# Attention operands in two 64-partition halves, with one shift row each, in a four-block transformer kernel

## The chip, the cores and the metric

The kernel runs on the 8 cores of one Trainium2 chip, two cores to each of the four sequences; a core computes all 512 tokens of its sequence where the next block needs them, and the 256 output tokens that it owns in the last block. The metric is the device time of the slowest core in microseconds (us). The times come from repeated executions; the trace comes from one profiled execution and is read on its slowest core, core 0. Engines: PE is TensorE (PEld its weight loads), DVE is VectorE, ACT is ScalarE, POOL is GpSimd, SP is SyncE, which here only issues DMAs.

## The reference

Four blocks of width 256, each an attention and an MLP of width 1024 with residuals, norms and conditioning. Block 0 has one head of 256. Blocks 1 to 3 have 16 heads of 16 values over 512 keys:

```
x = film/adaLN blocks:  x + gate * (softmax(q k^T / sqrt(16)) v) @ w_o ;  x + gate * mlp(norm(x))
block 3:  scores = q k^T / 4 - torus_dist * torus_scale[head];  masked keys -> -1e30
```

The products for q, k, v and the MLP are formed to float32 accuracy from parts: a value is a rounded `hi` plus a remainder `lo`, and a product is hi*hi + hi*lo + lo*hi.

## The kernel before

**Rings.** For blocks 1 to 3 the q and k of a head lie as columns in `q_ring` (128 partitions x 2 chunks of tokens x 16 heads x 256 tokens) and `k_ring` (128 x 16 heads x 512 tokens). Rows 0 to 47 of a head hold its parts: in `k_ring` hi, lo, hi, in `q_ring` hi, hi, lo, 16 rows each, so that one matmul over 128 partitions gives the sum of the three products. The rows come from `stage`, where ACT (`round_part`) and DVE (`split_part`) write them, by DMAs that SP issues: `load_k` and `load_q`, three DMAs each for a chunk of 256 tokens (`head_parts` is the source). A DMA of this kind has 256 KB in runs of 1 KB.

**Selector rows.** Rows 64 to 67 of `q_ring` (`SHIFT`) hold the negated maxima of the four heads of a group, and rows 64 to 67 of `k_ring` a 1 for the head's own and 0 for the others. So a matmul over 128 partitions gives the score less its maximum. The other rows up to 127 are zero. They come from a DRAM scratch `sel_rows`, copied there once from an input (672 KB) and loaded at the start of block 1 into rows 48 to 127 of `k_ring` (2560 KB); `q_ring` is cleared by a memset of POOL, which stands in its queue between the last step of block 0's second norm and `gate_rows`.

**Blocks 1 and 2: the loop.** `attention(l)` goes in steps; every engine walks the same list of steps in its own queue. A step has a *peak* (`peak`: untransposed scores, two matmuls of 256 columns, or from unit 32 on one of 512), whose maximum DVE takes (`peak_max`, banks 0, 1, 5 of PSUM); then, 8 steps later in the list, the *turned scores* (`turned_scores`, two matmuls of 256 columns, banks 2 and 3), of which ACT takes the exponential (`exp`); and every second step four `values` matmuls into 32-column tiles (each is listed twice in the profile, since float32 goes in two passes). Every fourth pair of steps holds a group: `turn_shift` turns the maxima, ACT copies them (`keep_shift`), SP spreads them into `q_ring` (`spread_shift`, one DMA of 16 KB), and `turn_denominators`, `spread_reciprocals` and `proj_part` follow one in each pair. There are 64 units a block, so the steps from 52 on have turned scores and values alone. 12 of the peaks go ahead of the loop (`early_peaks`), with fill-in matmuls (`keep_warm`).

```
for s in range(STEPS):
    if EARLY + s < U:
        peak(l, EARLY + s)
    u = s - LEAD
    if 0 <= u < U:
        turned_scores(l, u)
    u -= LAGV
    if u >= 0 and u % 2 == 1:
        values(l, u // GU, u % GU // 2)
```

**Block 3.** `attention3` has per unit one matmul of scores (`scores3`, 512 columns), the minimum and addition on DVE (`max3`), the exponential on ACT (`exp3`), four transposes on PE (`turn3`), a copy on ACT or DVE (`copy3`), and for every 8 units a stretch of `values3`. The q parts are loaded by ACT's own DMA queue (`load_q3`); the mask bias is a row of `k_ring`.

Of the kernel before, what the change touches and what calls it, by code (L numbers as in the profile page):

```python
# [26 lines left out]
P = 128  # L27
# [19 lines left out]
SHIFT = 2 * Q4  # L47
MASK_BIG = 2.0 ** 100
# [76 lines left out]
def blocks_kernel(nc, x_in, cond_in, ada_w, ada_b, vecs, rows_in, gate_rows_in, gain_rows_in, wqkv, wo0, wo, w1, w2, dist_in,  # L125
                  tscale, mask, sel, identity, out):
    sel_scr = nc.dram_tensor("sel_rows", (P - KR + GH, GH * N), F32, kind="Internal").ap()
    mask_scr = nc.dram_tensor("mask_bias", (1, N), F32, kind="Internal").ap()

    with ExitStack() as ctx:  # L130
# [14 lines left out]
        def sem(name):  # L145
# [19 lines left out]
        q_ring = sb("q_ring", [P, 2, H, NC], F32R)  # L165
        ada_rest = sb_at(q_ring_at, "ada_rest", [P, DT, P * (NADA - ADA_TILES[0])])
        k_ring_at = top[0]
        k_ring = sb("k_ring", [P, H, N], F32R)
        ada_first = sb_at(k_ring_at, "ada_first", [P, DT, P * ADA_TILES[0]])
        probs0 = sb_at(k_ring_at + 8 * KB, "probs0", [P, NT, N])  # L170
        probsT0 = sb_at(k_ring_at + 16 * KB, "probsT0", [P, NT, N])
        ada_rows = sb_at(k_ring_at + 24 * KB, "ada_rows", [P, 2, N])
        gain_rows = sb_at(k_ring_at + 28 * KB, "gain_rows", [P, 3, D])
# [5 lines left out]
                   sb_at(q_ring_at + 16 * KB, "probsT3_1", [P, GH, NT, NC])]  # L179
# [58 lines left out]
                 "consts_set q_cleared cond_cleared cond_formed ada_summed ada_kept ada_turned ada_biased gates_summed gates_linked gates_set gates_ready "  # L238
# [40 lines left out]
        def head_parts(at, c):  # L279

            return stage[:, at, :, toks(c)].bitcast(F32)
# [33 lines left out]
        def _(sp):  # L315
# [16 lines left out]
            sp.dma_start(sel_scr, sel).then_inc(S["sel_kept"], 16)  # L332
# [20 lines left out]
            def load_k(l, c):  # L353
                for r, part, ready in ((0, 0, "k_rounded"), (2, 0, "k_rounded"), (1, 1, "k_split")):
                    sp.wait_ge(S[ready], seq(l, c))
                    sp.dma_start(k_ring[HD * r:HD * (r + 1), :, toks(c)].bitcast(F32), head_parts(2 + part, c)).then_inc(k_loaded[c], 16)

            def load_q(l, c):
                for r, part, ready in ((0, 0, "q_rounded"), (1, 0, "q_rounded"), (2, 1, "q_split")):
                    sp.wait_ge(S[ready], seq(l, c))  # L360
                    sp.dma_start(q_ring[HD * r:HD * (r + 1), c, :, :].bitcast(F32), head_parts(part, c)).then_inc(q_loaded[c], 16)
# [203 lines left out]
        def _(pe):  # L565
# [163 lines left out]
            def turned_scores(l, u):  # L729
                gg, kt, pair = u // GU, u % GU // 2, u % 2  # L730
                c = gg // G
                if u == 0:

                    pe.wait_ge(q_loaded[1], 48 * l)
# [993 lines left out]
```

## Time and profile before

| | |
|---|---|
| median of 3 runs | 500.3 us (499.54 to 500.99) |
| span of the profiled execution, slowest core | 496.1 us |
| spans of the other cores | 490.1 to 493.0 us |
| busy share of the span | PE 77%, PEld 61%, DVE 61%, ACT 44%, POOL 27% |

A time of its own for the profiled execution is not given apart from its span; the median of the runs lies 4.2 us above the span of its slowest core. The span runs from the first to the last instruction. Busy shares are unions of the recorded instructions. Ends of matmuls are modelled, so distances between starts are the better measure of PE.

### The profile page before, as it was taken

What the parts mean: (1) busy time and instruction counts of PE and PEld (TensorE: products, weight loads), DVE (VectorE), ACT (ScalarE), POOL (GpSimd) and SP (SyncE); (2) the same over time, 40 slices, a digit from 0 to 9 for tenths busy, and PEclk for the clock granted to TensorE, in tenths of its full rate; (3) what the DMA queues carried; (4) which work ended last, traced back from release to release, by engine and by line L of the source; (5) the groups of instructions that cost most, each with busy time, mean ns of one, the idle gap of its engine ahead of it and who ended that gap; (6) DMA issues with size and microseconds to landing.
All of it is one profiled execution on the core that took longest, in us unless ns stands there. A gap on an engine that the chain in (4) does not pass through costs nothing. (4 is left out here: it accounts for less than half of the span.)

```text
span 496.1 us, 7221 instructions; the slowest of 8 cores (490.1 to 496.1 us)
## 1 busy us (share of the span) xinstructions
PE 383.9 (77%) x2758; PEld 302.3 (61%) x2758; DVE 301.0 (61%) x611; ACT 217.3 (44%) x454; POOL 134.4 (27%) x85
## 2 busy tenths in 40 slices
PE   6478977954587999798938488998889825867867
PEld 5476766954565666477928365665578823545557
DVE  1993378634578666537527667675457624997352
ACT  3263233410045566654603054657544313975433
POOL 0790265100015301604011037005232102744010
PEclk9888989996969899899988678999899975979899
DMA  7895000791764200000190932200000399000000
GB/s 192 263 341 180 2 1 1 183 134 23 94 124 155 81 2 4 3 4 8 29 100 20 108 131 86 67 3 6 0 10 1 41 117 244 3 1 0 1 0 22
DMA packets 14222, 34.54 MB, mean 70 GB/s; under 512 B 1626, under 2 KB 10459, under 8 KB 12444
## 3 DMA queue, kind: packets, MB, share of 16 engines
q1 hardware_dynamic: 13372, 33.29, 30.7%
q10 hardware_dynamic: 816, 0.79, 1.5%
q8 instruction: 22, 0.36, 0.3%
q14 instruction: 12, 0.10, 0.1%
HBM read 24.90 MB, written 0.95 MB: 52 GB/s over the span
## 5 line engine op out<-in xcount | busy, mean ns | idle before, releaser
L1076 ACT ACTIVATE probsT<-ps 128x512 f32<-128x512 f32 x128 | 70.2, 595 | 46.7 <-PE ps L741 46.2
L433 POOL TENSOR_TENSOR rstd<-veps,neg_half 128x2 f32<-128x2 f32 x15 | 11.0, 734 | 198.6 <-DVE veps L1304 164.0
L1414 DVE TENSOR_REDUCE neg_part<-ps 128x2 f32<-128x512 f32 x64 | 41.0, 685 | 37.5 <-PE ps L694 37.5
L741 PE MATMUL ps<-q_ring,k_ring 128*128 128x256 f32 x256 | 55.3, 311 | 3.5 <-DMA q_ring<-shift 3.5
L694 PE MATMUL ps<-k_ring,q_ring 128*128 128x256 f32 x128 | 30.9, 371 | 31.4 <-DMA q_ring<-stage 10.7
L1421 DVE TENSOR_REDUCE neg_max<-ps 128x1 f32<-128x512 f32 x64 | 42.4, 686 | 20.5 <-PE ps L702 20.5
L741 PEld LDWEIGHTS ps<-q_ring,k_ring 128*128 128x128 f32 x256 | 46.9, 208 | 11.9 <-ACT probsT L1076 4.2
L1543 DVE TENSOR_TENSOR hid_lo<-hid,hid_hi 128x256 fp32r<-128x256 f32 x56 | 33.0, 596 | 26.2 <-ACT hid_hi L1138 26.2
L694 PEld LDWEIGHTS ps<-k_ring,q_ring 128*128 128x128 f32 x128 | 24.3, 254 | 37.5 <-issue 20.2
L1137 ACT ACTIVATE hid<-ps,vec 128x256 f32<-128x256 f32 x56 | 26.5, 473 | 44.7 <-PE ps L908 44.7
L1015 ACT ACTIVATE h_hi<-hf 128x256 fp32r<-128x256 f32 x30 | 12.5, 417 | 73.4 <-DVE hf L1324 72.9
L754 PE MATMUL ps<-probsT,v_aug 128*32 128x256 f32 x512 | 42.3, 406 | 0.7 <-ACT shift L1069 0.7
L919 PE MATMUL ps<-w_hi,hid_hi 128*128 128x256 f32 x112 | 33.3, 298 | 8.4 <-DVE hid_lo L1543 8.3
L455 POOL TENSOR_TENSOR w_lo<-w,w_hi 128x512 fp32r<-128x512 f32 (+1 forms) x14 | 38.0, 2711 | 1.1
L908 PE MATMUL ps<-h_hi,w_hi 128*128 128x256 f32 x112 | 34.4, 307 | 2.9 <-ACT hid_hi L1138 2.0
L1105 ACT ACTIVATE probs<-probs,neg_max 128x512 f32<-128x512 f32 x32 | 23.0, 720 | 26.3 <-DVE neg_max L1494 26.3
L1494 DVE CUSTOM_DVE_ANT_0 probs<-dist_h,ps 128x512 f32<-128x512 f32 x32 | 21.4, 677 | 20.2 <-PE ps L839 20.2
L702 PE MATMUL ps<-k_ring,q_ring 128*128 128x512 f32 x64 | 30.2, 471 | 4.0 <-DVE neg_max L1421 4.0
L919 PE MATMUL ps<-w_lo,hid_hi 128*128 128x256 f32 x112 | 32.1, 287 | 0.0
L919 PE MATMUL ps<-w_hi,hid_lo 128*128 128x256 f32 x112 | 32.0, 286 | 0.0
L908 PE MATMUL ps<-h_lo,w_hi 128*128 128x256 f32 x112 | 31.9, 285 | 0.0
L908 PE MATMUL ps<-h_hi,w_lo 128*128 128x256 f32 x112 | 31.8, 284 | 0.0
(163 smaller groups left out, 948.7 us busy)
## 6 DMA issues: line engine op xcount, KB each, us to landing
w<-in_w SPq DMA_DIRECT2D x8, 1024.0 KB, 10.0
k_ring<-stage SPq DMA_DIRECT2D x18, 256.0 KB, 7.0
ada_rest<-in_ada_w SPq DMA_DIRECT2D x1, 3584.0 KB, 30.6
w_qkv<-in_wqkv SPq DMA_DIRECT2D x4, 768.0 KB, 7.6
q_ring<-stage SPq DMA_DIRECT2D x12, 256.0 KB, 11.3
k_ring<-sel_rows SPq DMA_DIRECT2D x1, 2560.0 KB
w_o<-in_wo SPq DMA_DIRECT2D x3, 512.0 KB, 3.4
rows<-in_rows SPq DMA_DIRECT2D x1, 1152.0 KB, 18.4
```

Of the source, the lines that this page charges most:

```text
L455: last = TT(lo, w, hi, ALU.subtract)
L694: last = mm(ps[:, bank, NC * j:NC * (j + 1)], q_ring[:, 0, i, P * qt:P * (qt + 1)], k_ring[:, i, toks(half)], start=True, stop=True)
L702: mm(ps[:, bank, :], q_ring[:, 1, i, P * qt:P * (qt + 1)], k_ring[:, i, :], start=True, stop=True).then_inc(S["peak_ready"], 1)
L741: last = mm(ps[:, TS[u % 2], NC * j:NC * (j + 1)], k_ring[:, i, P * kt:P * (kt + 1)], q_ring[:, c, i, :], start=True, stop=True)
L754: last = mm(ps[Q4 * j:Q4 * (j + 1), OB, 0:NC], v_aug[:, kt, gg % G * GH + j, :], probsT[:, (u + j // 2) % PT, NC * (j % 2):NC * (j % 2 + 1 ...
L908: last = mm(ps[:, PK[f % 2], 0:NC], w[:, t, P * f:P * (f + 1)], a[:, c, t, :], start=(k == 0), stop=(k == len(terms) - 1))
L919: last = mm(ps[:, MLP_BANK[c], D * i:D * (i + 1)], a[:, f % RING, tok], w[:, f, :], start=(f == 0 and k == 0 and i == 0), stop=(f == FT - ...
L1076: A(probsT[:, u % PT, :], ps[:, TS[u % 2], :], ACT.Exp).then_inc(S["exp_done"], 1)
L1137: A(hid[:, f % RING, :], ps[:, PK[f % 2], 0:NC], GELU[l], bias=b).then_inc(S["hid_ready"], 1)
L1414: V.tensor_reduce(neg_part[:, half, g, qt, 2 * pair:2 * (pair + 1)], ps[:, bank, :].rearrange("p (j n) -> p j n", j=2), AX.X, ALU.max, neg ...
L1421: V.tensor_reduce(neg_max[:, gg, qt, j:j + 1], ps[:, bank, :], AX.X, ALU.max, negate=True).then_inc(S["max_done"], 1)
L1543: TT(hid_lo[:, f % RING, :], hid[:, f % RING, :], hid_hi[:, f % RING, :], ALU.subtract).then_inc(S["hid_split"], 1)
```

## The change

The parts of heads go in two halves of 64 partitions. `stage` holds the 256 columns of q or k as 2 x 128 rows; tile 0 goes to partitions 0 to 47 and tile 1 to 64 to 111, so `q_ring` and `k_ring` have 8 places instead of 16, each with a head in either half, and half the bytes. Partition 48 of a half (112 in the other) is its shift row: the negated maximum of that one head in `q_ring`, ones in `k_ring`. The peaks' matmuls read 48 partitions, the turned scores' 49. In a step of the loop the peaks take one half (`m % 2`, `e % 2`) and the turned scores the other (`(u + 1) % 2`), and they change sides with every step. Each DMA of parts becomes two of half the size, the DMA of a shift two of 2 KB. `sel_rows`, the zero rows, the 2560 KB load, the reload of zero rows at block 2 and POOL's memset of `q_ring` are gone; a scratch of one row of ones (16 KB a half) is left. In block 3 the shift row of `q_ring` holds ones and that of `k_ring` the mask bias, in both halves. `ada_rest` and `gain_rows`, which lay over the rings, have places of their own, and the arrays that lay over `k_ring` in block 0 lie over `q_ring` and `k_ring` as they now are.

```diff
-    sel_scr = nc.dram_tensor("sel_rows", (P - KR + GH, GH * N), F32, kind="Internal").ap()
+    one_row = nc.dram_tensor("one_row", (1, GH * N), F32, kind="Internal").ap()
...
-        q_ring = sb("q_ring", [P, 2, H, NC], F32R)
+        q_ring = sb("q_ring", [P, 2, HS, NC], F32R)
...
+        def head_parts(at, r, c):
+            return stage[:, at, r, toks(c)].bitcast(F32)
+        def ring_rows(r, n):
+            return slice(HALF_P * r, HALF_P * r + n)
...
             def load_k(l, c):
-                for r, part, ready in ((0, 0, "k_rounded"), (2, 0, "k_rounded"), (1, 1, "k_split")):
+                for n, part, ready in ((0, 0, "k_rounded"), (2, 0, "k_rounded"), (1, 1, "k_split")):
                     sp.wait_ge(S[ready], seq(l, c))
-                    sp.dma_start(k_ring[HD * r:HD * (r + 1), :, toks(c)].bitcast(F32), head_parts(2 + part, c)).then_inc(k_loaded[c], 16)
+                    for r in range(2):
+                        at = HALF_P * r + HD * n
+                        sp.dma_start(k_ring[at:at + HD, :, toks(c)].bitcast(F32), head_parts(2 + part, r, c)).then_inc(k_loaded[c], 16)
...
             def spread_shift(l, gg):
-                sp.dma_start(q_ring[SHIFT:SHIFT + GH, c, GH * g:GH * (g + 1), :].bitcast(F32),
-                             shift[SHIFT:SHIFT + GH, :].bitcast(F32).unsqueeze(1).broadcast_to([GH, GH, NC])).then_inc(S["shift_set"], 16)
+                for r in range(2):
+                    at = HALF_P * r + KR
+                    sp.dma_start(q_ring[at:at + 1, c, 2 * g:2 * (g + 1), :].bitcast(F32),
+                                 shift[SHIFT + r:SHIFT + GH:2, :].bitcast(F32)).then_inc(S["shift_set"], 16)
...
-                    sp.dma_start(k_ring[KR:P, :, :].bitcast(F32).rearrange("r (g j) n -> r g (j n)", g=G),
-                                 sel_scr[0:P - KR, :].unsqueeze(1).broadcast_to([P - KR, G, GH * N])).then_inc(S["sel_loaded"], 16)
-                    sp.wait_ge(S["q_cleared"], 1)
+                    for r in range(2):
+                        at = HALF_P * r + KR
+                        sp.dma_start(k_ring[at:at + 1, :, :].bitcast(F32), one_row.unsqueeze(1).broadcast_to([1, HS // GH, GH * N])).then_inc(S["sel_loaded"], 16)
...
-            pool.wait_ge(S["ada_summed"], 2)
-            nc.gpsimd.memset(q_ring[:].bitcast(F32), 0.0).then_inc(S["q_cleared"], 1)
...
-                        last = mm(ps[:, bank, NC * j:NC * (j + 1)], q_ring[:, 0, i, P * qt:P * (qt + 1)], k_ring[:, i, toks(half)],
+                        last = mm(ps[:, bank, NC * j:NC * (j + 1)], q_ring[rows_r, 0, i, P * qt:P * (qt + 1)], k_ring[rows_r, i, toks(half)],
...
-                    gg, j, qt = p // GU, p % GU // CT, p % CT
-                    i = gg % G * GH + j
-                    mm(ps[:, bank, :], q_ring[:, 1, i, P * qt:P * (qt + 1)], k_ring[:, i, :], start=True, stop=True).then_inc(S["peak_ready"], 1)
+                    gg, e = p // GU, p % GU
+                    r, qt, i = e % 2, e // 2 % 2, gg % G * 2 + e // 4
+                    mm(ps[:, bank, :], q_ring[ring_rows(r, KR), 1, i, P * qt:P * (qt + 1)], k_ring[ring_rows(r, KR), i, :],
+                       start=True, stop=True).then_inc(S["peak_ready"], 1)
...
-                gg, kt, pair = u // GU, u % GU // 2, u % 2
+                gg, kt, r = u // GU, u % GU // 2, (u + 1) % 2
+                c, rows_r = gg // G, ring_rows(r, KR + 1)
-                    last = mm(ps[:, TS[u % 2], NC * j:NC * (j + 1)], k_ring[:, i, P * kt:P * (kt + 1)],
-                              q_ring[:, c, i, :], start=True, stop=True)
+                    last = mm(ps[:, TS[u % 2], NC * j:NC * (j + 1)], k_ring[rows_r, i, P * kt:P * (kt + 1)],
+                              q_ring[rows_r, c, i, :], start=True, stop=True)
...
-                mm(ps[:, PK[u % len(PK)], :], q_ring[:, 0, i, P * qt:P * (qt + 1)], k_ring[:, i, :],
+                rows_r = ring_rows(i % 2, KR + 1)
+                mm(ps[:, PK[u % len(PK)], :], q_ring[rows_r, 0, i // 2, P * qt:P * (qt + 1)], k_ring[rows_r, i // 2, :],
```

**The order of instructions.** SP's queue at block 2, before: the zero rows, the parts of both chunks, then the first shift and the load of the projection's weights.

```order
L388 DMA q_ring<-sel_rows 4x8x1024
L356 DMA k_ring<-stage 16x16x256 x3
L361 DMA q_ring<-stage 16x16x256 x3
L356 DMA k_ring<-stage 16x16x256 x3
L361 DMA q_ring<-stage 16x16x256 x3
L367 DMA q_ring<-shift 4x4x256
L342 DMA w_o<-in_wo 128x1024
```

And in the changed kernel, at the same place:

```order
L364 DMA k_ring<-stage 16x8x256 x6
L371 DMA q_ring<-stage 16x8x256 x6
L364 DMA k_ring<-stage 16x8x256 x6
L371 DMA q_ring<-stage 16x8x256 x6
L379 DMA q_ring<-shift 1x2x256 x2
L348 DMA w_o<-in_wo 128x1024
```

The load of zero rows is gone, each DMA of parts is two of half its size, and the shift is two DMAs of two runs.

PE's queue in block 1, one pair of steps with its values and the turning of denominators, in the changed kernel (L705 is the peak, L745 the turned scores, L758 the values, L770 `turn_denominators`):

```order
L705 MATMUL ps<-k_ring,q_ring 128x512
L745 MATMUL ps<-q_ring,k_ring 128x256 x2
L705 MATMUL ps<-k_ring,q_ring 128x512
L745 MATMUL ps<-q_ring,k_ring 128x256 x2
L758 MATMUL ps<-probsT,v_aug 32x256 x4
L770 MATMUL ps<-ident,va 128x128 x2
L705 MATMUL ps<-k_ring,q_ring 128x512
```

The rows and their order are those of before, where the lines are L702, L741, L754 and L766. The program counts 2249 matmuls in both kernels; what differs is the tile of the array that each takes. Between neighbours in PE's queue the kind of tile (128 rows x 128 columns, 128 x 32, 64 x 128, 32 x 128) changes 154 times before and 262 times in the changed kernel: 26 times more in block 1, 26 more in block 2 and 56 more in block 3. Of the 26, 12 stand in the loop at steps 20 to 51 (behind each `turn_denominators`, `spread_reciprocals` and `proj_part`), 8 in its steps from 52 on and 6 ahead of it.

## Rows read from the trace of the kernel before

**Rows 1.** Page head: span of the profiled execution
```profile
span 496.1 us, 7221 instructions; the slowest of 8 cores (490.1 to 496.1 us)
```

**Rows 2.** Timeline of PE in block 1 at full clock: start, us, what
```profile
167.51 0.50 PE L702 MATMUL ps<-k_ring,q_ring 128*128 128x512 f32 x1
...
168.08 0.40 PE L702 MATMUL ps<-k_ring,q_ring 128*128 128x512 f32 x1
168.31 0.40 PE L741 MATMUL ps<-q_ring,k_ring 128*128 128x256 f32 x2
...
171.30 0.48 PE L702 MATMUL ps<-k_ring,q_ring 128*128 128x512 f32 x1
...
173.77 0.58 PE L702 MATMUL ps<-k_ring,q_ring 128*128 128x512 f32 x1
...
175.99 0.50 PE L702 MATMUL ps<-k_ring,q_ring 128*128 128x512 f32 x1
```

**Rows 3.** Stretches: us, then busy PE, PEld, DVE, ACT, POOL, clock, DMA share, GB/s
```profile
143.00:212.00 69.00, 62.55 (x492) 41.73 (x496) 45.38 (x77) 40.34 (x79) 23.14 (x9) 0.93 0.15 50
...
165.00:176.00 11.00, 11.00 (x90) 7.45 (x89) 7.19 (x13) 6.19 (x12) 1.93 (x1) 1.00 0.21 74
414.70:464.00 49.30, 39.19 (x253) 25.36 (x254) 42.18 (x96) 35.06 (x86) 23.07 (x23) 0.83 0.11 46
```

**Rows 4.** Timeline of DVE, two peaks' maxima in a row
```profile
168.04 1.29 DVE L1421 TENSOR_REDUCE neg_max<-ps 128x1 f32<-128x512 f32 x2 [0.84 <-PE ps L702]
```

**Rows 5.** Timeline of PE in block 3: four transposes in a row, and one
```profile
432.74 0.60 PE L847 MATMUL ps<-ident,probs 128*128 128x128 f32 x4
...
433.42 0.27 PE L847 MATMUL ps<-ident,probs 128*128 128x128 f32 x1
```

**Rows 6.** Timeline in block 0: from a matmul on 128 rows to one on 32
```profile
75.75 0.28 PE L919 MATMUL ps<-w_hi,hid_lo 128*128 128x256 f32 x1
75.96 0.29 PEld L593 LDWEIGHTS ps<-ada_rows,ones 32*128 32x128 f32 x2
```

**Rows 7.** Timeline of PE in block 1: two peaks of 2 x 256, a pair of steps apart
```profile
150.71 0.50 PE L694 MATMUL ps<-k_ring,q_ring 128*128 128x256 f32 x2
...
152.42 0.51 PE L694 MATMUL ps<-k_ring,q_ring 128*128 128x256 f32 x2
```

**Rows 8.** Timeline of PE late in block 1: turned scores and values alone
```profile
196.94 0.64 PE L754 MATMUL ps<-probsT,v_aug 128*32 128x256 f32 x8
...
198.39 0.42 PE L754 MATMUL ps<-probsT,v_aug 128*32 128x256 f32 x4
```

**Rows 9.** Timeline in block 0: POOL's memset, DVE under it, PE's wait
```profile
71.58 6.93 POOL L514 MEMSET q_ring<- 128x8192 f32 x1
74.11 4.43 DVE L1253 TENSOR_SCALAR par<-ada 128x2 f32<-128x2 f32 x1
...
80.05 0.69 PE L593 MATMUL ps<-ada_rows,ones 32*128 32x256 f32 x2 [1.77 <-DVE gates L1280]
```

**Rows 10.** Timelines of SP and PE at the start of blocks 1 and 2
```profile
98.43 2.01 SPq L356 DMA_DIRECT2D k_ring<-stage  x3
117.26 0.98 PE L694 MATMUL ps<-k_ring,q_ring 128*128 128x256 f32 x3 [10.73 <-DMA q_ring<-stage]
...
244.87 1.96 SPq L356 DMA_DIRECT2D k_ring<-stage  x3
260.23 0.98 PE L694 MATMUL ps<-k_ring,q_ring 128*128 128x256 f32 x3 [8.27 <-issue]
```

**Rows 11.** Timelines of SP and PE at the first shift of block 2
```profile
284.71 0.69 SPq L367 DMA_DIRECT2D q_ring<-shift  x1
287.36 0.76 PE L741 MATMUL ps<-q_ring,k_ring 128*128 128x256 f32 x2 [1.50 <-DMA q_ring<-shift]
```

**Rows 12.** Timeline of PE in block 1 at half clock
```profile
161.32 0.70 PE L702 MATMUL ps<-k_ring,q_ring 128*128 128x512 f32 x1
165.29 0.58 PE L702 MATMUL ps<-k_ring,q_ring 128*128 128x512 f32 x1
```

More of the change, by code:

```diff
@@ L47 @@
 SHIFT = 2 * Q4
+HALF_P = P // 2
+HS = H // 2
 MASK_BIG = 2.0 ** 100
@@ L164, in blocks_kernel @@
         q_ring_at = top[0]
-        q_ring = sb("q_ring", [P, 2, H, NC], F32R)
[L166 to L173, printed above, removed]
+        q_ring = sb("q_ring", [P, 2, HS, NC], F32R)
+        k_ring = sb("k_ring", [P, HS, N], F32R)
+        ada_first = sb_at(q_ring_at, "ada_first", [P, DT, P * ADA_TILES[0]])
+        probs0 = sb_at(q_ring_at + 8 * KB, "probs0", [P, NT, N])
+        probsT0 = sb_at(q_ring_at + 16 * KB, "probsT0", [P, NT, N])
+        ada_rows = sb_at(q_ring_at + 24 * KB, "ada_rows", [P, 2, N])
+        aux_at = top[0]
+        ada_rest = sb("ada_rest", [P, DT, P * (NADA - ADA_TILES[0])])
+        gain_rows = sb("gain_rows", [P, 3, D])
         v_aug = sb("v_aug", [P, NT, H, Q4])
@@ L1042, in round_q, with load_q3 @@
                     round_part(l, c, q32, 0, Q_BANK[c], "q", HEAD_SCALE if l == 1 else -HEAD_SCALE)
-            def load_q3(part, rows, ready):
+            def load_q3(part, parts, ready):
                 act.wait_ge(S[ready], seq(LAST, 0))
-                for r in rows:
-                    act.dma_start(q_ring[HD * r:HD * (r + 1), 0, :, :].bitcast(F32), head_parts(part, 0)).then_inc(q_loaded[0], 16)
+                for n in parts:
+                    for r in range(2):
+                        at = HALF_P * r + HD * n
+                        act.dma_start(q_ring[at:at + HD, 0, :, :].bitcast(F32), head_parts(part, r, 0)).then_inc(q_loaded[0], 16)
             def exp0(i):
@@ L1412, in peak_max @@
                     half, m = HALVES_ORDER[p]
-                    g, pair, qt = m // GM, m % GM // CT, m % CT
-                    V.tensor_reduce(neg_part[:, half, g, qt, 2 * pair:2 * (pair + 1)], ps[:, bank, :].rearrange("p (j n) -> p j n", j=2),
+                    g, r, qt = m // GM, m % 2, m % GM // 2
+                    V.tensor_reduce(neg_part[:, half, g, qt, r:GH:2], ps[:, bank, :].rearrange("p (j n) -> p j n", j=2),
                                     AX.X, ALU.max, negate=True).then_inc(S["max_done"], 1)
```

72 lines of the change are left out of this document (33 added, 39 removed).

## The prediction

> **What bounds the kernel now.** I read the page head first: the sum below is made against a span of 496.1 us [rows 1], and the median of the runs, 500.3, lies 4.2 above it. I carry that over, so a change of the span is a change of the time. Then the stretches. In block 1 at full clock PE is busy for the whole of 11 us, DVE for 7.19, ACT for 6.19 [rows 3]. The timeline of PE says the same by starts: from a peak of 512 columns to the turned scores behind it (two of 256) are 0.24 us, and a group of eight steps goes from 167.51 to 175.99, 8.48 us, with no idle row in it [rows 2]. DVE waits for PE before its maxima [rows 4]. So the loops of blocks 1 and 2 are bound by the order and rate of PE. In block 3 PE is busy 39.19 of 49.30 us and DVE 42.18 [rows 3]: DVE leads there, with PE and ACT close behind. Ahead of the loops PE waits for transfers: 10.73 us at the start of block 1 [rows 10].
>
> **1. Memset.** POOL clears `q_ring` from 71.58 to 78.51. A DVE operation on 128 x 2 elements begins at 74.11 and takes 4.43, to 78.54, the end of the memset; PE then idles 1.77 for DVE's gates [rows 9]. Without the memset DVE is some 4 us earlier and this idle time goes: **-1.8**. POOL's gate rows, which stand behind the memset, need DVE's gates anyway.
>
> **2. Selector load.** From SP's first ring DMA to PE's first peak block 1 takes 117.26 - 98.43 = 18.8 us, block 2 260.23 - 244.87 = 15.4 [rows 10]. The difference is the 2560 KB load issued ahead of the first, which still occupies the DMA engines. It goes: **-3.4**. The copy of 672 KB at the start and the zero rows of block 2 lie beside other work, with nobody waiting near them: 0. Their cover, the loads of block 0 and its last MLP, stays.
>
> **3. Twice the DMAs.** The six ring DMAs of a chunk become twelve, with the same bytes in the same 1 KB runs. SP issues three in 2.01 us [rows 10], 0.67 each, so twelve take 8.0 of the 15.4: the transfers still set the end, 0. From below, the landing follows the issue: 8.0 plus the 2.65 from a shift's issue to PE's start [rows 11] is 10.7 in place of 15.4, 4.7 less for each of two starts. From above, six more completions at an issue's 0.67, had they to follow one another, are +4.0 a start. The bytes are the same, which is nearest to the trace, so 0; both ends go into the range. In block 3 ACT issues six q DMAs instead of three, 2 us more, under a backlog of transfers: 0. The first shift of a block is waited for, 2.65 from issue to use [rows 11]; a second DMA behind it adds one issue, 0.67, in both blocks: **+1.3**. The later shifts have five steps of lead, over 4 us, and stay hidden.
>
> **4. The loop, steps 20 to 51.** Four groups a block. The peak (0.24) and the turned scores (0.24) now use disjoint rows of the array. What the trace has of tiles working together is the values: eight records of 256 columns in 0.64 [rows 8], where eight one after another at 0.12 would take 0.95. Those are column tiles; no row shows two row tiles together. The bounds: full overlap saves 0.24 a step, none saves 0. I take full overlap, by the nearest row. Because the sides swap with each step, the next peak follows the turned scores on their side, and the next turned scores run beside it, so the gain holds from step to step. Eight steps: -1.9 a group.
>
> In the opposite direction go changes of tile. From a matmul on 128 rows that starts at 75.75 to the next weight load, on 32 rows, at 75.96 there are 0.21 us [rows 6]. The matmul's 256 columns take 0.12 of it, so 0.09 pass with neither; and the load is now bare. Four transposes in a row take 0.60 and one alone 0.27 [rows 5], so loads of 128 columns follow at (0.60 - 0.27) / 3 = 0.11. One change costs about 0.20. A group has three more of them: +0.6. Net -1.3 a group, eight groups: **-10.4**. A group then takes 7.2 us; DVE needs 7.19/11.00 of 8.48 = 5.5 and ACT 4.8 [rows 3], so PE still leads and nothing caps the gain.
>
> TensorE: Matmul & The Clock Gate of the Trainium skill, in Part 3 (Packing small matmuls), lets small matmuls in different row groups run at once; by it this term is the one taken, by the trace's silence alone it could be the +4.8 of rival B.
>
> **5. Steps 13 to 19.** Peaks are 2 x 256 columns and the values have begun: a pair of steps takes 152.42 - 150.71 = 1.71 [rows 7]. Overlap would save 0.48 of it, but DVE's two maxima take 1.29 [rows 4], so 0.4. Steps before 13 have no values and are already DVE's. Seven pairs over two blocks: **-2.8**.
>
> **6. Steps from 52 on.** Without peaks nothing overlaps. A pair takes 198.39 - 196.94 = 1.45 [rows 8], and eight new changes of tile a block stand there at 0.20: at most +3.2, at least 0. PE is the engine whose order sets the pair, so near the upper end: **+2.4**. The six ahead of each loop lie mostly under DVE's norm and maxima: between 0 and 2.4, **+0.8**.
>
> **7. Block 3.** Scores on 49 rows alternate with transposes on 128: 56 new changes, 11.2 us of PE work, and nothing overlaps. PE has 49.30 - 39.19 = 10.1 us free [rows 3], but not where it stands in the cycle that runs from a copy over transpose and scores back. Between 0 and 11.2; nearer to 0, since the free time is almost as long: **+3.0**.
>
> **Sum:** -1.8 - 3.4 + 1.3 - 10.4 - 2.8 + 2.4 + 0.8 + 3.0 = -10.9; 500.3 - 10.9 = **489.4**. This case, with terms 3, 6 and 7 off by half of their ways, spans about 484 to 495.
>
> **Rivals.**
>
> *A. Weight loads stay in one line.* Matmuls overlap, but the loads of 128 columns follow one another at 0.11, whatever half they are for. A step with a 512 peak has three, 0.33 instead of 0.24 at full overlap; one with two 256 peaks four, 0.44 of today's 0.48. Then term 4 is 8 x (0.6 - 8 x 0.14) = -4.2 and term 5 -0.4: 489.4 + 6.2 + 2.4 = 498.0. For it: the matmul of a transpose has 128 columns, 0.06, and still they start a load's 0.11 apart [rows 5]. Against it: the eight values, each with a load of its own, start under 0.08 apart [rows 8]. The same page, in its section LDWEIGHTS, has the time of a load go by its columns and not by its rows, so 48 rows would cost what 128 do. Chance 0.20.
>
> *B. Row tiles do not run together* (slower). One matmul streams at a time, as now, and the changes of tile come on top. The place is the step of the loops in blocks 1 and 2. Term 4 turns into 24 x 0.20 = +4.8, term 5 into 0: 489.4 + 15.2 + 2.8 = 507.4. The other terms are -5.2 and +7.5, so the kernel is slower as soon as terms 4 and 5 fall short of -2.3: with less than some four tenths of the 0.24 hidden. For it: no two row tiles meet in this trace. Against it: the column tiles do run together. Chance 0.18.
>
> *C. The clock.* Half clock stretches the same work: a pair with a projection takes 165.29 - 161.32 = 3.97 [rows 12] against 173.77 - 171.30 = 2.47 at full clock [rows 2]. The granted clock was 0.93 over block 1's loop, where PE is dense, and 0.83 in block 3, where it is not [rows 3]. If the loops of blocks 1 and 2 (about 137 us) fell to 0.83 as well, 0.1 x 2 of them, 27 us, would newly run at half clock; at 2.47/3.97 of the speed that loses 10.3: 499.7, about no change. For it: a product now fills 48 of 128 rows. Against it: PE's stream stays nearly gapless in term 4. Chance 0.15.
>
> *D. Transfers follow their issue,* the lower end of term 3, by half or more: 480 to 485. For it: more, smaller DMAs spread over the queues; against it: the bytes are the same. Chance 0.05; the main case keeps 0.42.
>
> **Numbers.** 484 to 508 takes in most of the main case, A, C, the lower half of what B can be and a bit of D: about 8 in 10. 0.3% (1.5 us) is about what a measurement of this kernel can tell from none. Faster by more: main 0.42, A 0.12, D 0.05, C 0.04, together 0.63. Within: A 0.06, C 0.05, 0.11. Slower: B 0.18, C 0.06, A 0.02, 0.26.
>
> **What would show it.** In the profile after: a group of eight steps in block 1 at full clock near 7.2 us (A 7.9, B 9.1); peak and turned scores of one step starting together instead of 0.24 apart; DVE's 4.43 operation gone, and the 1.77 before the gate matmul; 15.4 from first ring DMA to first peak in both blocks; the first turned scores 3.3 after their shift's issue; block 3's matmuls of scores from first to last some 3 us longer than 49.3; a granted clock of 0.9 or more in the loops. The prediction is wrong if the group stays at 8.5 or more, or if the clock falls in the loops.

## The result, and the profile after

The changed kernel takes 500.9 us (median of 20 runs, 499.29 to 515.91), the kernel before 498.4 (median of 20 runs, which hold the three shown above). The ratio is 1.0047, with a 95% interval of 1.0029 to 1.0065: slower by half a per cent, where 489.4 was forecast. In a few runs, such as the one of 515.91, the cores of one die were granted a lower clock; every ratio here leaves those runs out, and each is taken to runs of the kernel before that were measured beside.

The page head, the lines of the clock and the DMA engines in 40 slices, and two costly groups, of the changed kernel:

```profile
span 498.6 us, 7269 instructions; the slowest of 8 cores (492.8 to 498.6 us)
PEclk9887989996759999699958557998799955588899
DMA  7992000090932200000627432000000792000000
L745 PE MATMUL ps<-q_ring,k_ring 49*128 49x256 f32 x256 | 54.9, 370 | 3.9 <-DMA q_ring<-shift 3.5
L697 PE MATMUL ps<-k_ring,q_ring 48*128 48x256 f32 x128 | 30.2, 435 | 24.6 <-issue 12.8
```

Mean granted clock of the slowest core, before and after (the lists of cores):

```profile
core 0: 496.1 us, clock 0.904
```
```profile
core 5: 498.6 us, clock 0.843
```

The clock is lower by 0.06 over the whole span. To see where time went, I cut each of the eight cores at the same starts and took medians (in brackets the granted clock):

| stretch | before | after | |
|---|---|---|---|
| start to first peak of block 1 | 116.6 | 110.2 | -6.4 |
| first peak to first turned scores, block 1 | 26.6 | 25.4 | -1.2 |
| block 1, steps 8 to 19 | 11.2 (0.85) | 13.2 (0.50) | +2.0 |
| block 1, steps 20 to 51 | 34.2 (1.00) | 34.6 (0.94) | +0.4 |
| block 1, steps from 52 on | 20.3 (0.92) | 21.0 (0.82) | +0.7 |
| block 2, steps 8 to 19 | 11.4 (0.85) | 13.2 (0.50) | +1.8 |
| block 2, steps 20 to 51 | 35.2 (0.98) | 33.4 (0.98) | -1.8 |
| block 2, steps from 52 on | 20.9 (0.88) | 20.9 (0.85) | 0 |
| first to last scores of block 3 | 47.5 (0.84) | 56.5 (0.69) | +9.0 |

(Steps 8 to 19 run from the first turned scores to the first peak of 512 columns, steps 20 to 51 to the last one. What is left, between the blocks, is within 1 us each.) Nearly all of the gain is ahead of the first loop; from the first turned scores on the two loops together take 3.1 us more, and block 3 took back more than the start brought.

Windows of block 1's loop: first the kernel before, core 0, steps 8 to 19 and 20 to 51; then the changed kernel, core 5, the three stretches and block 3's scores. The columns are those of [rows 3], which has block 3 before as 39.19 busy us of PE in 49.30, at 0.83:

```profile
143.40:154.60 11.20, 11.20 (x87) 8.23 (x87) 7.67 (x13) 7.00 (x13) 4.59 (x3) 0.85 0.32 116
154.60:191.40 36.80, 34.15 (x259) 22.92 (x259) 26.40 (x44) 19.55 (x38) 8.75 (x2) 0.95 0.16 53
```

```profile
138.40:151.20 12.80, 12.73 (x88) 7.64 (x88) 8.74 (x14) 6.89 (x13) 6.33 (x3) 0.52 0.38 123
151.20:184.80 33.60, 28.43 (x258) 16.19 (x259) 24.57 (x43) 19.45 (x38) 7.00 (x2) 1.00 0.17 57
184.80:206.00 21.20, 18.05 (x148) 9.20 (x144) 10.72 (x22) 13.69 (x27) 9.79 (x5) 0.82 0.00 1
409.40:466.00 56.60, 51.99 (x250) 28.52 (x250) 42.62 (x95) 35.79 (x86) 23.14 (x23) 0.69 0.10 40
```

In steps 20 to 51 PE is busy 28.43 of 33.60 us after the change: 5.2 us of idle time, where core 0 before had 2.65 in 36.80. In the last row it is busy 51.99 of 56.60, at a clock of 0.69: there PE has become the bound.

A group of eight steps of block 1, timeline of the changed kernel (PE, and DVE in its second pair):

```profile
160.74 0.50 PE L705 MATMUL ps<-k_ring,q_ring 48*128 48x512 f32 x1
160.75 0.62 PE L745 MATMUL ps<-q_ring,k_ring 49*128 49x256 f32 x3
...
161.84 0.64 PE L758 MATMUL ps<-probsT,v_aug 128*32 128x256 f32 x8 [0.35 <-ACT shift L1076]
...
162.78 0.50 PE L705 MATMUL ps<-k_ring,q_ring 48*128 48x512 f32 x1
...
163.32 0.69 DVE L1429 TENSOR_REDUCE neg_max<-ps 128x1 f32<-128x512 f32 x1 [0.75 <-PE ps L705]
...
163.93 0.20 DVE L1441 RECIPROCAL rec<-ps 128x8 f32<-128x8 f32 x1
164.16 0.29 DVE L1443 COPY rec_x<-rec 128x256 f32<-128x256 f32 x1
...
164.50 0.44 PE L777 MATMUL ps<-ident,rec_x 128*128 128x128 f32 x2 [0.42 <-DVE rec_x L1443]
164.87 0.50 PE L705 MATMUL ps<-k_ring,q_ring 48*128 48x512 f32 x1
...
166.48 1.13 PE L805 MATMUL ps<-w_o,va 128*128 128x256 f32 x4 [0.30 <-DVE va L1455]
167.54 0.50 PE L705 MATMUL ps<-k_ring,q_ring 48*128 48x512 f32 x1
...
169.22 0.50 PE L705 MATMUL ps<-k_ring,q_ring 48*128 48x512 f32 x1
```

Peak and turned scores start 0.01 us apart where they were 0.24 apart [rows 2]: the halves do run together. Yet the group goes from 160.74 to 169.22, 8.48 us, to the hundredth what it took before. Its pairs are 2.04, 2.09, 2.67 and 1.68; in [rows 2] the third pair (171.30 to 173.77) is 2.47 and the fourth 2.22. Only the fourth became shorter. Each of the other three now has an idle time in brackets, behind ACT or DVE.

**First theory.** Two causes that my sum had not: chains over DVE and ACT that PE's own work had just covered, and a clock that falls because a matmul fills fewer rows (with tile changes as the rival cause).

### The profile page after: what moved, and what is told of

Read it like the earlier page. It is cut to its first block and busy times, and to the rows that moved or that the text cites. A ratio compares the mean times of both kernels' runs of the same rounds, so it can differ in the third digit from the quotient of the medians.

```text
span 498.6 us, 7269 instructions; the slowest of 8 cores (492.8 to 498.6 us)
## 1 busy us (share of the span) xinstructions
PE 401.1 (80%) x2758; PEld 292.4 (59%) x2758; DVE 295.8 (59%) x611; ACT 217.8 (44%) x454; POOL 127.6 (26%) x84
## 5 line engine op out<-in xcount | busy, mean ns | idle before, releaser
L745 PE MATMUL ps<-q_ring,k_ring 49*128 49x256 f32 x256 | 54.9, 370 | 3.9 <-DMA q_ring<-shift 3.5
L758 PE MATMUL ps<-probsT,v_aug 128*32 128x256 f32 x512 | 49.6, 469 | 3.6 <-ACT shift L1076 3.6
L697 PE MATMUL ps<-k_ring,q_ring 48*128 48x256 f32 x128 | 30.2, 435 | 24.6 <-issue 12.8
L745 PEld LDWEIGHTS ps<-q_ring,k_ring 49*128 49x128 f32 x256 | 37.3, 231 | 12.2 <-issue 6.2
L697 PEld LDWEIGHTS ps<-k_ring,q_ring 48*128 48x128 f32 x128 | 23.0, 292 | 34.4 <-issue 14.6
L1020 ACT ACTIVATE h_hi<-hf 128x256 fp32r<-128x256 f32 x30 | 12.4, 416 | 66.4 <-DVE hf L1331 65.9
L844 PE MATMUL ps<-k_ring,q_ring 49*128 49x512 f32 x32 | 19.6, 644 | 14.1 <-DMA k_ring<-stage 12.8
```

The costliest lines, as they stand in the source:

```text
L697: last = mm(ps[:, bank, NC * j:NC * (j + 1)], q_ring[rows_r, 0, i, P * qt:P * (qt + 1)], k_ring[rows_r, i, toks(half)], start=True, stop=True)
L745: last = mm(ps[:, TS[u % 2], NC * j:NC * (j + 1)], k_ring[rows_r, i, P * kt:P * (kt + 1)], q_ring[rows_r, c, i, :], start=True, stop=True)
L758: last = mm(ps[Q4 * j:Q4 * (j + 1), OB, 0:NC], v_aug[:, kt, gg % G * GH + j, :], probsT[:, (u + 1 - j % 2) % PT, NC * (j // 2):NC * (j // ...
```

## Chains in the loops

**e1_order: DVE's small steps ahead of the maximum.**

```diff
-                    if EARLY + s < U:
-                        peak_max(l, EARLY + s)
                     for gg in DTR_AT:
                         if s == DTR_AT[gg] + 1:
                             reciprocals(l, gg)
                         if s == SPREAD_AT[gg] + 1:
                             normalise(l, gg)
+                    if EARLY + s < U:
+                        peak_max(l, EARLY + s)
```

> The changed kernel with one edit: in each step of the loops of blocks 1 and 2, DVE takes the reciprocals and the normalisation ahead of the maximum of that step, not behind it. Theory 1 (chains): peak and turned scores do overlap, but two of the four pairs of a group are as long as the chain from a peak over DVE's maximum and reciprocal (or normalisation) back to PE, which was just hidden before. With that chain a maximum shorter, the pair with the spread of reciprocals falls from 2.09 us to about 1.7, the pair with the projection from 2.67 to about 2.35, the pairs of 2.03 and 1.67 stay; a group 8.46 -> 7.7, eight groups -6 us, the kernel 495. Rival 2 (PE's own time, tile changes and bare loads fill the pairs): the group stays at 8.46 and the kernel at 501. Rival 3 (clock): the group at full clock falls as in theory 1, but more of the loops runs at half clock, and the kernel gains under 3 us.

Measured: 495.3 us, ratio to the kernel before 0.9912 (0.9880 to 0.9944). Timeline of PE, the group's pairs:

```profile
167.46 0.50 PE L705 MATMUL ps<-k_ring,q_ring 48*128 48x512 f32 x1
...
169.49 0.49 PE L705 MATMUL ps<-k_ring,q_ring 48*128 48x512 f32 x1
...
171.11 0.49 PE L705 MATMUL ps<-k_ring,q_ring 48*128 48x512 f32 x1
...
173.40 0.50 PE L705 MATMUL ps<-k_ring,q_ring 48*128 48x512 f32 x1
...
175.07 0.50 PE L705 MATMUL ps<-k_ring,q_ring 48*128 48x512 f32 x1
```

The pairs are 2.03, 1.62, 2.29 and 1.67: 7.61, as the chain theory had it. Steps 20 to 51 take 30.6 and 30.1 us (medians of the cores) in place of 34.6 and 33.4. The rival (PE's own time fills the pairs) falls. The first pair keeps its wait, 0.35; without it the group would take 7.26 (an estimate), close to the 7.2 of the prediction. Why it waits: PE turns the maxima, ACT copies the values out and then the shift (they share a bank of PSUM, one after the other), and only then may the next values start. That chain I did not try to shorten.

Not every group is as short. In the one ahead of it, on the same core, the pair with the reciprocals goes from 160.76 to 163.49, 2.73 in place of 1.62. DVE's copy, elsewhere 0.30 long, takes 1.96 there, to 163.07, just behind the end of an operation of POOL that scales the weights (158.38 + 4.54 = 162.92):

```profile
158.38 4.54 POOL L498 TENSOR_TENSOR w<-w,gates 128x2048 f32<-128x2048 f32 x1 [5.69 <-DMA w<-in_w]
161.11 1.96 DVE L1443 COPY rec_x<-rec 128x256 f32<-128x256 f32 x1
```

**e2_same_half: peaks in the half of the turned scores.**

```diff
-                    g, r, qt = m // GM, m % 2, m % GM // 2
+                    g, r, qt = m // GM, (m + 1) % 2, m % GM // 2
...
-                    r, qt, i = e % 2, e // 2 % 2, gg % G * 2 + e // 4
+                    r, qt, i = (e + 1) % 2, e // 2 % 2, gg % G * 2 + e // 4
```

> The changed kernel, with peaks taking the same half as the turned scores of their step, so that no two of them can overlap; all DMAs, rows, and changes of tile as in the changed kernel. It separates two causes of the lower clock. If the clock falls because products fill only 48 or 49 of 128 rows, it stays at 0.80 to 0.85 in the loops. If it falls because PE idles in the loops, it goes back to about 0.92, since PE then is the bound again. Time of a group at full clock: 8.48 as before plus three tile changes at 0.2 = 9.1 if PE bounds it (theory 1: the chains are shorter than that), eight groups +5 us; the kernel 504 to 508. If the overlap gave nothing, the group would stay at 8.46 and the kernel at 501.

Measured: 500.5 us, 1.0056 (1.0024 to 1.0088), no difference from the changed kernel that these intervals can tell. The experiment did not do what I had put down (the overlap stayed, so it says nothing of a kernel without it, nor of the clock), and the timeline shows why:

```profile
169.34 0.51 PE L705 MATMUL ps<-k_ring,q_ring 48*128 48x512 f32 x2
169.68 0.41 PE L745 MATMUL ps<-q_ring,k_ring 49*128 49x256 f32 x4
```

The two peaks of a pair of steps stand in PE's queue with two turned scores between them. They start together (0.01 apart in the records), each in its half, and all four turned scores follow. Each half works through its own instructions in order and does not wait for those of the other half that stand ahead of it. So which half a product takes within a step hardly matters; both halves need only have equal work within the pair. TensorE: Matmul & The Clock Gate of the Trainium skill has, in Part 3 (Packing small matmuls), such matmuls of different row groups start together; by that, the trace agrees. The same page says under "What happens when you issue a matmul" that matmuls stay in program order; between row groups, the starts of this run say otherwise.

## The clock

**b1_68rows: the kernel before, read over 68 partitions instead of 128.** The rows left out are zeros.

```diff
-                    last = mm(ps[:, TS[u % 2], NC * j:NC * (j + 1)], k_ring[:, i, P * kt:P * (kt + 1)],
-                              q_ring[:, c, i, :], start=True, stop=True)
+                    last = mm(ps[:, TS[u % 2], NC * j:NC * (j + 1)], k_ring[0:SHIFT + GH, i, P * kt:P * (kt + 1)],
+                              q_ring[0:SHIFT + GH, c, i, :], start=True, stop=True)
```

(and so for both forms of the peak and for `scores3`)

> The kernel before, with peaks, turned scores and the scores of block 3 read over partitions 0 to 67 instead of 0 to 127 (the rows left out are zero, so the products are the same), which leaves tiles of 128 rows and no tile change. If the clock depends on how many rows a matmul fills, the granted clock falls below 0.92 in the loops and below 0.83 in block 3, and the kernel is some 5 us slower than before; if it depends on PE's idle time or on tile changes, nothing moves: 498 us, 0.92 and 0.83.

Measured: 533.2 us, 1.0676 (1.0621 to 1.0731). Windows of block 1's loop on its slowest core:

```profile
146.00:163.20 17.20, 17.12 (x86) 11.87 (x86) 7.90 (x13) 7.54 (x13) 8.80 (x3) 0.50 0.21 74
163.20:207.40 44.20, 44.20 (x258) 29.05 (x258) 22.57 (x42) 20.08 (x38) 4.53 (x1) 0.70 0.13 44
```

Nothing else moved: at full clock a group still takes 8.48, PE is busy 17.12 of 17.20 and 44.20 of 44.20 us, there is no new tile change. The granted clock alone fell, to 0.50 in steps 8 to 19 on every core (17.1 us where the kernel before takes 11.2) and to between 0.59 and 0.85 in steps 20 to 51. So in this kernel the rows that a matmul reads count for the clock, even when they hold zeros. I had priced this at 5 us; it is 34. That rows are the cause in the changed kernel's own steps 8 to 19 too (0.50, with 48 and 49 rows and no new tile change) is argued from this run and not shown. They are not the whole of it: with two such matmuls at a time its steps 20 to 51 kept 0.94 and 0.98, above the 0.84 and 0.77 (medians of the cores) of this run. Block 3 hardly moved with 68 rows: 47.3 to 48.8 us as before, clock 0.76 to 0.85 where it had been 0.83 to 0.85. So the rows are not what happened there.

**b2_64rows: the same with 64 partitions.** The edit is that of b1_68rows with `0:64`, which makes them tiles of 64 rows, all in one half, plus `scale=0.001` in the exponential.

> The kernel before, with peaks, turned scores and the scores of block 3 read over partitions 0 to 63: all on one half of the array, so nothing of them can run side by side, and with the tile changes of the changed kernel. It leaves out the shift row and the mask row, and scales the exponential's argument by 0.001 to keep it finite. Against the run over 68 rows (128-row tiles, no changes, groups of 8.48 at full clock) it shows what tile changes cost and what they do to the clock. If a tile change costs 0.2, a group at full clock is 8.48 + 3 x 0.2 = 9.1; if more than that of it hides, 8.5 to 8.9. If block 3's lower clock of the changed kernel comes from tile changes, it is there too: first to last scores 56, clock 0.69; if from rows alone, it would already have shown with 68 rows, and block 3 stays at 48 and 0.83. In the loops the clock is at or under the 0.68 to 0.77 of the 68 rows, and the kernel at 530 to 550.

Measured: 568.6 us, 1.1381 (1.1326 to 1.1437). Two groups of its timeline, one at half and one at full clock (first peak of each and of the next):

```profile
176.58 0.79 PE L702 MATMUL ps<-k_ring,q_ring 64*128 64x512 f32 x1
...
192.72 0.50 PE L702 MATMUL ps<-k_ring,q_ring 64*128 64x512 f32 x1
...
201.78 0.50 PE L702 MATMUL ps<-k_ring,q_ring 64*128 64x512 f32 x1
...
210.82 0.50 PE L702 MATMUL ps<-k_ring,q_ring 64*128 64x512 f32 x1
```

At full clock 9.04 where 68 rows take 8.48: three tile changes a group cost 0.56, 0.19 each, close to the 0.20 of term 4. TensorEngine Tiling (Array Packing) of the Trainium skill, under Key Properties, lets a change of tiling mode drain the array; by that, the trace agrees. This is also the kernel without any overlap: 9.04 against 7.61 in e1_order is what two halves bring at full clock, 1.43 a group, with 0.35 of waiting still in the 7.61. The kernel is slower than the 530 to 550 that I expected: in steps 20 to 51 the cores were granted 0.50 to 0.85, where 68 rows had 0.59 to 0.85. Block 3 went to 55.7 to 57.2 us at 0.69 to 0.71, like the changed kernel (56.5, 0.69), where four rows more and no tile change had left it at 47.5 and 0.83 (medians). So in block 3 it is the tile changes; e4_s3_full and e5_s3_dma below take them out of the changed kernel.

**How they do it there.** Timeline of PE in block 3 of the changed kernel, at half clock and at full:

```profile
424.66 0.79 PE L844 MATMUL ps<-k_ring,q_ring 49*128 49x512 f32 x1
425.38 1.11 PE L852 MATMUL ps<-ident,probs 128*128 128x128 f32 x4
426.43 0.79 PE L844 MATMUL ps<-k_ring,q_ring 49*128 49x512 f32 x1
...
435.04 0.50 PE L844 MATMUL ps<-k_ring,q_ring 49*128 49x512 f32 x1
435.47 0.66 PE L852 MATMUL ps<-ident,probs 128*128 128x128 f32 x4
436.06 0.49 PE L844 MATMUL ps<-k_ring,q_ring 49*128 49x512 f32 x1
```

A unit costs PE 1.02 at full clock, against 433.10 - 432.43 = 0.67 between two `scores3` in a row before: two changes, 0.35. DVE and ACT feed a unit every 1.28 us (the scores before started at 417.51, 418.81 and 420.09), and 1.02 would still hide behind them. But at half clock it is 1.77, and on this core PE is granted half clock for the first 24.5 us, up to 434.0 (the three 5s in a row in the second half of the PEclk line), though it is busy 23.66 of them. Why the clock stays low there no run shows. Term 7 priced the changes at full clock only.

**e4_s3_full: block 3's scores over 128 partitions.** Each half's q goes to its own place of `q_ring` (block 3 uses only one of two), with zeros in the other half's rows.

```diff
-                rows_r = ring_rows(i % 2, KR + 1)
-                mm(ps[:, PK[u % len(PK)], :], q_ring[rows_r, 0, i // 2, P * qt:P * (qt + 1)], k_ring[rows_r, i // 2, :],
+                mm(ps[:, PK[u % len(PK)], :], q_ring[:, i % 2, i // 2, P * qt:P * (qt + 1)], k_ring[:, i // 2, :],
...
+                        nc.gpsimd.memset(q_ring[:].bitcast(F32), 0.0).then_inc(S["rings_cleared"], 1)
+                        nc.gpsimd.memset(k_ring[:].bitcast(F32), 0.0).then_inc(S["rings_cleared"], 1)
```

> The changed kernel, with the scores of block 3 over all 128 partitions: q parts of one half in chunk place 0, of the other in place 1, zeros elsewhere in q_ring, so that each product is still one head's; POOL clears both rings once ahead of block 3's loads (two memsets, about 3.5 us each, with POOL idle there). Block 3 then has no tile changes between scores and transposes. If the changes (or the rows) cost the 8 us there: first to last matmul of scores 56.5 -> 48.5, the clock there 0.69 -> 0.83, the kernel about 493. If block 3 is longer for another reason (the arrival of q and k, a lower clock carried in from ahead), it stays at 55 or more and the kernel at 500.

Measured: 501.5 us, 1.0025 (0.9996 to 1.0055). Block 3 did come back, to 48.7 us at 0.83 on nearly every core, but the stretch ahead of it, from the last turned scores of block 2 to the first scores, went from 59.1 to 67.1. POOL and DVE there:

```profile
377.27 3.51 POOL L524 MEMSET q_ring<- 128x4096 f32 x1
380.72 3.50 POOL L525 MEMSET k_ring<- 128x4096 f32 x1
```
```profile
377.35 7.34 DVE L1324 TENSOR_SCALAR z<-x,mv,rstd 128x256 f32<-128x256 f32 x2 [0.20 <-POOL rstd L438]
```

The row holds two operations; the first, 7.02 us long, starts beside the first memset and ends only after the second: the pattern of [rows 9] again. I had placed the memsets by POOL's idle time and not looked at DVE's row. SBUF — State Buffer of the Trainium skill, in "SBUF: two separate sides", has GpSimd and some VectorE operations take one pair of ports in turn, each for its whole length; by that, the trace agrees.

**e5_s3_dma: the zeros by DMA.** As e4_s3_full, without the memsets:

```diff
+                    sp.wait_ge(S["scores_ready"], unit(l - 1, U - 1))
+                    for a, b, c in ((KR + 1, P, 0), (0, HALF_P + KR, 1), (HALF_P + KR + 1, P, 1)):
+                        sp.dma_start(q_ring[a:b, c, :, :].bitcast(F32), zero_row.broadcast_to([b - a, GH * N])).then_inc(S["rings_cleared"], 16)
...
```

(and two DMAs more for the same rows of `k_ring`)

> The changed kernel with the scores of block 3 over 128 partitions, as in e4_s3_full, but the zeros come by five DMAs (2.1 MB) that SP issues behind the last turned scores of block 2, in place of POOL's two memsets. If the 7.5 us that e4_s3_full lost ahead of block 3 were DVE's operation held up by the memsets (7.34 us for z), they go and the gain in block 3 stays: 59.2 from the last turned scores to the first scores, 48.7 from first to last scores, clock there 0.83, the kernel about 493. If the zeros by DMA delay SP's later loads or block 3's, the first of the two is over 61.

Measured: 491.4 us, 0.9838 (0.9814 to 0.9862): 59.1 ahead of block 3, 47.3 from first to last scores (medians). Window of its block 3:

```profile
409.40:457.00 47.60, 36.60 (x247) 24.18 (x248) 42.07 (x95) 34.96 (x86) 23.09 (x23) 0.87 0.12 51
```

**f1_order_s3: e1_order and e5_s3_dma together.**

> e5_s3_dma and e1_order together: DVE's reciprocals and normalisation ahead of the maximum, and block 3's scores over 128 partitions with zeros by DMA. If the two causes are separate, the gains add: -5.6 and -7.8 from the changed kernel's 500.9 gives 487.5, 0.978 of the kernel before. If the clock takes back part of it, 490 or more.

Measured: 485.5 us, 0.9707 (0.9680 to 0.9735). The gains add: from 500.9 us, 5.6 (e1_order) and 9.5 (e5_s3_dma, more than the 7.8 expected) make 485.8.

**g1_64rows: f1_order_s3 with turned scores over all 64 partitions of a half**, the added rows being zeros.

```diff
-                c, rows_r = gg // G, ring_rows(r, KR + 1)
+                c, rows_r = gg // G, ring_rows(r, HALF_P)
```

> f1_order_s3 with the turned scores read over the whole 64 partitions of a half, the 15 rows above the shift row being zero (loaded once ahead of block 1: four DMAs, 1 MB, the same matmuls in number, columns and tile kind). The runs over 68 and over 128 rows differed by the clock alone. If rows count, zeros or not, the granted clock in the loops rises from 0.85 towards 0.92 and the two loops take 2 to 4 us less together, against about 1 us more for the load: 483 to 485. If 49 and 64 rows are the same to the clock: 0.85, and 486 to 487.

Measured: 482.7 us, 0.9684 (0.9660 to 0.9708), the fastest kernel here. From f1_order_s3 the intervals don't separate it. Steps 8 to 19 took 12.4 and 11.7 us at 0.53 and 0.58, against 13.0 and 13.2 at 0.51 and 0.50, which fits the theory that rows count; steps 20 to 51 of block 2 took 34.1 at 0.90 against 30.2 at 0.99, which does not. As a test of 49 against 64 rows it is inconclusive.

## The start of block 1

**b3_split_dma: the kernel before, each ring DMA split in two.**

```diff
-                    sp.dma_start(k_ring[HD * r:HD * (r + 1), :, toks(c)].bitcast(F32), head_parts(2 + part, c)).then_inc(k_loaded[c], 16)
+                    for t in range(2):
+                        sp.dma_start(k_ring[HD * r:HD * (r + 1), t::2, toks(c)].bitcast(F32), stage[:, 2 + part, t, toks(c)].bitcast(F32)).then_inc(k_loaded[c], 16)
```

> The kernel before, with each ring DMA of 256 KB split in two of 128 KB (even and odd heads), same bytes and same rows. In the changed kernel the first peak came 14.2 us behind the first ring DMA in block 1 and 13.6 in block 2, against 18.8 and 15.4 before. If the splitting is what brings 15.4 to 13.6, it does so here too, and block 1 still has its selector load: about 17.5 and 14; the kernel 2 to 4 us faster, 495 to 497. If the 8 destination partitions of a half matter and not the number of DMAs, 18.8 and 15.4 stay and the time is that of before, or 1 us more for issues.

Measured: 498.7 us, 0.9979 (0.9959 to 0.9998). In block 2 twelve DMAs land from 244.20 (issue) to 259.5, 15.3 us: splitting alone brings nothing. In the changed kernel the same count of DMAs and bytes takes 14.2 us in block 1 and 13.6 in block 2; what differs is where they write (16 partitions of the one and of the other half in turn, and neighbouring heads instead of every second one). Which of it makes them 1 to 2 us faster stays open.

**a2_load: a load of 2560 KB put back into the changed kernel.**

```diff
+                    sp.dma_start(ada_rest[:, :, 0:2560], ada_w[:, :, P * ADA_TILES[0]:P * ADA_TILES[0] + 2560]).then_inc(S["more_loaded"], 16)
```

> The changed kernel with a load of 2560 KB put back ahead of the first ring DMAs (it loads a part of the conditioning weights again, into their own place, which nobody reads any more). If that load is what made block 1's start 3.4 us longer than block 2's, the first peak comes 17.6 us behind the first ring DMA instead of 14.2, and the kernel is at 504; if the transfers of that size fit beside the halves' smaller DMAs, it is under 2 us.

Measured: 500.0 us, 1.0030 (1.0007 to 1.0053), and the first peak at 109.7 (median) against 110.2. It cost nothing: issued at 85.8 (median), it landed between 93.4 and 99.3, about when the first ring DMAs (95.7) went out.

**a1_clear: POOL's clearing put back.**

```diff
             pool.wait_ge(S["ada_summed"], 2)
+            for n in range(2):
+                if n:
+                    pool.wait_ge(S["q_cleared"], 1)
+                nc.gpsimd.memset(q_ring[:].bitcast(F32), 0.0).then_inc(S["q_cleared"], 1)
```

(SP waits for both memsets ahead of its load of the ones.)

> The changed kernel with POOL's clearing put back ahead of the gate rows (two memsets of 4096 elements a partition in place of one of 8192). The changed kernel issues its first ring DMA at 95.9 us, the kernel before at 98.4. If the clearing made that difference, it is 98.4 again and the first peak 2.5 us later, the kernel 503.4. If PE's idle time ahead of the gate matmul was its whole price: 1.8, 502.7. If DVE's held operation was off the path: 0.

Measured: 505.1 us, 1.0135 (1.0070 to 1.0200). First ring DMA and PE's wait ahead of the gate matmul:

```profile
99.45 3.80 SPq L364 DMA_DIRECT2D k_ring<-stage  x6
```
```profile
79.57 0.69 PE L601 MATMUL ps<-ada_rows,ones 32*128 32x256 f32 x2 [1.29 <-DVE gates L1293]
```

The first ring DMA goes out at 99.4 in place of 95.9, the first peak comes at 113.6 in place of 110.2 (medians): put back in this form the clearing costs 3.4 us, more than the idle time that I had read. Taking it out had brought the first ring DMA forward by 2.6, from 98.5 to 95.9. On core 0 PE idled 2.88 here, and the granted clock of the stretch from 80 to 90 us was 0.66; it was 1.00 in the changed kernel and also in the kernel before, so that part belongs to this run.

**a3_both: clearing and load.** The two edits together.

> The changed kernel with both put back: POOL's clearing as in a1_clear and the 2560 KB load as in a2_load. The load alone cost nothing: issued at 85.8, it was done before the first ring DMA went out at 95.7. If the clearing delays the gate rows and through them the issue of the load by 2.5 us, as before the change (88.5), then the load should still be running when the ring DMAs start: first peak 4 to 6 us later than in the changed kernel, more than the two alone together (2.5 + 0). If load and clearing do not depend on each other, 2.5 later, as in a1_clear.

Measured: 505.9 us, 1.0115 (1.0074 to 1.0157), first peak at 113.3 (median). The load adds nothing to the clearing. It reads another source and writes 128 partitions, not 80, so it is not the selector load; a load of that size is not enough to make block 1's start longer. What differs is when it is over. In the kernel before, on core 0, the packets of the selector load (8 KB each, those of the ring DMAs 1 KB) ran until 105.2, 6.8 us past the issue of the first ring DMA at 98.43. The load put back went in packets of 10 KB and, on the same core, was over at 97.7 in a2_load and at 97.3 in a3_both, as the ring's packets began or before. That fits a load that stood in nobody's way, and a selector load that did.

## Why the prediction was wrong, point by point

- **What bounds the kernel**: right by throughput, and incomplete. PE had no idle time in a group at full clock, but three chains, each nearly as long as the pair of steps it stands in, ran hidden beside it. One of them, from a pair's first peak over maximum and reciprocal to the spread of reciprocals, on the timeline of the kernel before:

```profile
169.40 0.48 PE L702 MATMUL ps<-k_ring,q_ring 128*128 128x512 f32 x1
...
171.11 0.44 PE L773 MATMUL ps<-ident,rec_x 128*128 128x128 f32 x2
```

  1.71 us, and without an idle time behind it; in the changed kernel 162.78 to 164.50, 1.72, the last 0.42 of it idle. The same chain, once covered, once bare.
- **Term 1** (-1.8): right in kind, too small in size. The first ring DMA went out 2.6 earlier, and putting the clearing back cost 3.4 (a1_clear). PE's idle time was not the whole price; where the rest comes from stays open.
- **Term 2** (-3.4): mis-sized. It was read on core 0, whose way from the first ring DMA to the first peak, 18.8, was the longest of the eight; the median is 18.0. In the changed kernel it is 14.3, 3.8 less. Without 1.2 to 1.8 from faster ring DMAs, 2.0 to 2.6 is left for the selector load.
- **Term 3** (+1.3): wrong in sign. The ring DMAs became 1.2 to 1.8 faster a start (15.4 to 13.6 in block 2; 14.2 in block 1), and the first turned scores came 2.44 us behind the issue of the first shift, against 2.5 to 3.4 before. The second DMA of a shift cost nothing that shows; the bytes of a shift also fell, from 16 to 4 KB.
- **Term 4** (-10.4): this is the step that failed. The two loops together changed by -1.4 in these steps. Its parts were close: a tile change cost 0.19 for 0.20, and with the chain over DVE shorter (e1_order) the group was 7.61, of which 0.35 is a wait, for the 7.2 forecast. What failed is "PE still leads and nothing caps the gain": it compared the busy time of DVE and ACT with the new group, and not the time that their answers take on their way back to PE. Those chains kept the group at 8.48.
- **Term 5** (-2.8): the second step that failed, by its clock. Measured +3.8 (over steps 8 to 19). Overlap was there (13.2 us against 17.1 without it, both at half clock, b1_68rows), but the clock fell from 0.85 to 0.50.
- **Term 6**: +2.4 for the late steps, measured +0.7; +0.8 ahead of the loops, where the stretch gained 1.2 and 0.7.
- **Term 7** (+3.0): the third, +9.0. The changes were rightly placed and counted, 0.35 for two; the half clock of most of the stretch was not in the price.
- **The sum**: term 4 misses by 9.0 us, term 5 by 6.6 and term 7 by 6.0, all to the slow side. So the clock, left out of the sum, weighs about as much as the chains, or more.
- **Rivals.** A: loads did not stay in one line (two of different halves start 3 ns apart). B: fell. C: the clock was the right rival, though it fell less than its 0.83 in steps 20 to 51 and more in steps 8 to 19 and in block 3, and the value it gave, 499.7, is near the measured time by luck. It took the full gain of term 4 for granted and left block 3 alone. Its price of half clock came from a pair in which the clock rose again before the end ([rows 12]: the last peak is 0.58 long, and a peak at half clock takes 0.79 in b2_64rows), so 0.62 of the speed is too much; the groups of b2_64rows have 9.04 / 16.14 = 0.56. And it had no word of the chains: with the one over DVE shortened the kernel is at 495.

The measured time lies inside the range, on the side that had a chance of 0.26. The forecast was a gain of 10.9 us and the result is a small loss; that the range holds it is owed to its width, which was there for rivals A and B, and neither came true.

## What to carry to other kernels

A busy share says what an engine can give, not when its answer comes: before a bound engine is made faster, follow each chain that leaves it and returns within one loop turn, and compare its length with the turn's new length. Price tile changes and half-filled arrays at half clock too: reading 68 rows in place of 128 cost this kernel 34 us by the granted clock alone. When memory is to be cleared beside DVE's work, look at DVE's row and not at POOL's, and give it to the DMA queues.

## What the runs showed of the hardware

- The granted clock moved with the rows that matmuls read, zeros or not: 0.50 for 68 rows in steps 8 to 19 where 128 rows had 0.85, with the same instructions and PE busy 17.12 of 17.20 us.
- Matmuls on different halves of the array overtake each other: two peaks 0.01 apart, ahead of the turned scores that stand between them.
- A change between tiles of 64 and 128 rows costs 0.19 us at full clock; two in a unit of block 3 are 0.35.
- A VectorE operation beside two memsets of POOL (3.51 and 3.50 us) took 7.02 us and ended after the second; with the same zeros by DMA the stretch ahead of block 3 took 59.1, as without them.
- Six ring DMAs of 256 KB take 15.3 us from the first issue to the last landing, twelve of 128 KB the same, twelve of 128 KB into the two halves 13.6 to 14.2.
